# Graph attention kernel: which engine forms the third one-hot tile in the second layer

**Trace summary.** One profiled execution on the slowest core, in us unless ns is written; L12 is line 12 of the kernel. 1 busy time (PEld: TensorE's weight loads), 2 busy tenths in 40 slices (PEclk: granted clock), 3 DMA queues, 4 the chain that ended last, 5 costly groups with the idle time before them and its releaser, 6 DMA issues. The chain is left out here.

```text
span 2365.6 us, 36785 instructions
## 1 busy us (share of the span) xinstructions
PE 1691.1 (71%) x8687; PEld 1138.2 (48%) x8687; DVE 1809.9 (77%) x3765; ACT 1407.5 (59%) x5157; POOL 1005.2 (42%) x1068
## 2 busy tenths in 40 slices
PE   2874687877877767755999709677777777766198
PEld 0432455655555544353665505355555555544166
DVE  5977899999999976684542087799999999966731
ACT  1321499999999984241222113189999999982231
POOL 1322776767667620012000130477777777720012
PEclk9887799999999888557999959789999999988599
DMA  2101887888878751131333122577777777750031
GB/s 83 49 36 38 268 242 238 229 237 238 227 230 234 225 100 63 61 116 52 112 111 116 33 60 76 181 223 228 219 222 224 224 223 222 214 87 15 33 126 38
DMA packets 157865, 351.97 MB, mean 149 GB/s; under 512 B 32182, under 2 KB 67485, under 8 KB 157671
## 3 DMA queue, kind: packets, MB, share of 16 engines
q0 software_dynamic: 74048, 240.50, 34.8%
q1 hardware_dynamic: 83622, 109.22, 15.5%
HBM read 315.66 MB, written 33.95 MB: 148 GB/s over the span
## 5 line engine op out<-in xcount | busy, mean ns | idle before, releaser
L991 POOL DMA_INDIRECT L_att_ring<-kv_table,other_node x880 | 863.0, 981 | 471.2 <-issue 257.0
L1302 ACT ACTIVATE L_att_ring<-L_att_ring 128x64 f32<-128x64 f32 (+1 forms) x3520 | 803.3, 320 | 0.1
L1383 PE MATMUL L_att_pA<-L_att_ring,L_att_oh 128*128 128x260 f32 (+1 forms) x1760 | 499.8, 430 | 121.1 <-DVE L_att_ring L1150 61.3
L1383 PEld LDWEIGHTS L_att_pA<-L_att_ring,L_att_oh 128*128 128x128 f32 x1760 | 351.1, 213 | 220.0 <-issue 166.9
L1345 PE MATMUL L_att_pQ<-q_place,L_att_ohT 128*128 x2640 | 398.6, 295 | 52.9 <-issue 32.0
L1345 PEld LDWEIGHTS L_att_pQ<-q_place,L_att_ohT 128*128 128x128 bf16 x2640 | 251.2, 104 | 176.6 <-issue 115.1
L1057 DVE TENSOR_TENSOR L_att_ring<-L_att_pQ,L_att_ring 128x1024 f32<-128x1024 f32 x220 | 267.5, 1216 | 24.5 <-DMA L_att_ring<-kv_table,other_node 15.6
L1066 DVE TENSOR_REDUCE L_att_s<-L_att_ring 128x16 f32<-128x1024 f32 (+1 forms) x220 | 266.0, 1209 | 0.4
L1164 DVE TENSOR_TENSOR sums<-L_att_pA,sums 128x260 f32 (+1 forms) x440 | 185.9, 422 | 65.2 <-PE L_att_pA L1383 32.7
L1288 ACT ACTIVATE L_att_oh<-iota,low_of_node 128x128 f32<-128x128 f32 x664 | 209.6, 386 | 0.0
L2053 POOL DMA_INDIRECT combine_y<-expert_out,place x25 | 29.9, 1197 | 274.3 <-PEq L2048 267.0
(11 more groups left out here) (444 smaller groups left out, 2531.4 us busy)
## 6 DMA issues: line engine op xcount, KB each, us to landing
L_att_rows<-low_of_edge SPq DMA_DIRECT2D x112, 256.0 KB
moe_w<-in_L_ffn_w SPq DMA_DIRECT2D x16, 1024.0 KB, 8.6
L_att_rows<-type_of_edge SPq DMA_DIRECT2D x56, 256.0 KB
L_att_ring<-kv_table,other_node POOLq DMA_INDIRECT x880
kv_table<-L_qkv SPq DMA_DIRECT2D x52, 256.0 KB, 2.0
L_att_starts<-segment_starts SPq DMA_DIRECT2D x336, 4.0 KB
expert_in<-moe_zeros SPq DMA_DIRECT2D x8, 512.0 KB
moe_x<-expert_in SPq DMA_DIRECT2D x8, 512.0 KB, 8.9
```

Source lines behind the costliest of these rows:

```text
L991: nc.gpsimd.indirect_dma_start(out=ring[:, sl % RING, 0:2 * D], out_offset=None, in_=dram.kv, in_offset=bass.IndirectOffsetOnAxis(ap=c.oth ...
L1302: last = nc.scalar.activation(v, v, ACT.Copy, scale=ring[:, i, 2 * D + h:2 * D + h + 1])
L1383: last = nc.tensor.matmul(pA[gp % 2][:, :], oh[j][:, i, :], ring[:, gq % RQ * QUAD + i, D:2 * D + H], start=i % 2 == 0, stop=i % 2 == 1)
```

**Starting point.**

| | before |
|---|---|
| median of 3 runs | 2362.95 us |
| time of the profiled execution | 2367.44 us |
| its span | 2365.6 us |
| TensorE busy | 1691.1 us (71%) |
| VectorE busy | 1809.9 us (77%) |
| ScalarE busy | 1407.5 us (59%) |
| GpSimd busy | 1005.2 us (42%) |

**Task.**

```
x = x + _L1_gnn_ref(_layernorm(x), Wq, bq, Wk, bk, Wv, bv, Wo, bo, src, dst)

q, k, v = (h @ W + b).reshape(n, HD, HEADS)          # 8 heads of 32; q scaled
s = einsum('edh,edh->eh', q[rows], k[cols])
m = segment_max(s, rows);  e = exp(s - m[rows]);  z = segment_sum(e, rows)
out = segment_sum(e / z[rows] * v[cols], rows)
out.reshape(n, -1) @ Wo + bo
```

**Patch.** In the second layer the list of quads whose one-hot ScalarE forms becomes (0, 1, 2, 3). VectorE's `onehot(e, 2)`, one operation of 128x512, falls away in the 27 chunks that have a quad 2; ScalarE gets four Abs activations of 128x128 and one Relu of 128x512 for it, issued after the weights of quad 1 and before the one-hot and weights of quad 3. The first layer is as it was.

```diff
     SCALAR_WEIGHTS = (0, 1, 2, 3) if layer == 0 else (1, 3)
-    SCALAR_ONEHOTS = (0, 1, 3)
+    SCALAR_ONEHOTS = (0, 1, 3) if layer == 0 else (0, 1, 2, 3)
```

**Outcome.** The kernel now needs 0.79% more time.

The changed kernel takes 2379.2 us (median of 4 runs, 2377.08 to 2386.07) against 2362.84 us before: slower by 16.4 us, ratio 1.0079, 95% interval 1.0058 to 1.0101.

What follows compares the result with a forecast made beforehand. ScalarE was to become the engine setting the second layer's period: 0.4 to 0.6 us more a chunk over 27 chunks, 10.5 to 16 us, taken as 11.5 us, giving 2374.5 us, range 2367 to 2382.

Steps and rivals of the forecast that it cites:

- The costs of the two forms: Quad 2's one-hot, second layer: holds VectorE's queue 0.60 us, or ScalarE's 1.83 us as four Abs and a Relu.
- the sums of quad 2: TensorE's sums in the second layer: said to still wait for VectorE's weights, not the one-hot; little given back.
- the ends of the stage: Second layer's start: first exponents wait for VectorE anyway; little of the 10.5 to 16 us given back.
- counter-case: Second layer: VectorE, relieved 0.60 us a chunk, still sets most chunks; 16 us at most, 2360 us; faster 0.05, within 0.2% 0.10.

**Why the prediction was right in direction and too small in size.**

- **The main cause was named and is confirmed.** The prediction said that ScalarE was nearly as full as VectorE and that 1.83 us more a chunk would make it the engine that sets the period. Measured: 2379.2 us for 2362.84, ratio 1.0079 (1.0058 to 1.0101). With ScalarE's work added and VectorE's kept, the kernel took 2377.5 us; with the Relu left out, so that ScalarE got 1.3 us a chunk and not 1.83 while VectorE stayed relieved, it took 2363.4 us, no different from before. ScalarE's busy time in 400 us of the steady part rose from 372.9 to 393.6 us.
- **The costs of the two forms held.** 0.60 us of VectorE's queue against 1.83 us of ScalarE's were read before, and the trace after shows 1.83 us again. ScalarE's own chunk came out at 21.81 us, where 21.9 was said. The Trainium skill, "Perfetto Trace Analysis", section "Optimizing Scalar/DVE Operations", says that offloading to the scalar engine may make sense when VectorE is saturated. VectorE was, at 375.5 of 400 us, but so was ScalarE, at 372.9, and the same tile costs three times the queue time there.
- **The step that failed: what a chunk costs beyond ScalarE's work.** The prediction took 0.4 us a chunk, the least that ScalarE's work alone could cost, left 0.6 as the upper end, and gave 11.5 us in all. A chunk of the steady part became 0.74 us longer (21.46 to 22.20 us). The prediction looked at the sums of quad 2 alone and found them safe; the delayed ones are those of quad 3, whose weights now end 1.83 us later after the exponents. TensorE's gap ahead of them grew from 0.59 to 2.52 us; it ran at half its clock behind that and behind the next gap of 2.03 us, gave VectorE its queries 0.80 us and its sums 0.90 us late in every second chunk, and so left ScalarE waiting 0.6 us for diff every second time, though ScalarE is the full engine.
- **This is shown, and not only argued.** Of three repairs each took away a part: the same one-hot formed ahead of the exponents gave 2369.3 us (2363.5 before on the same chip) and chunks of 21.82 us; three constant matmuls in TensorE's gap ahead of the turned scores 2374.9 us (2365.5 before) and 21.89 us; TensorE's query product moved ahead of the delayed sums 2373.3 us (2365.5 before) and 21.89 us. Over 24 chunks the changed kernel takes 14.1 us more than before, and these three 6.4, 7.4 and 8.4 us more. So about half of the loss is ScalarE's work and the other half its place in the list.
- **Two errors of opposite sign, which is luck.** ScalarE's work alone cost 6 to 7 us in all (with the one-hot ahead of the exponents: 5.8 us by the medians, ratio 1.0029), less than the 10.5 to 16 us that the prediction gave it, and some of that is because the ends of the stage gave time back, which the prediction put at little. The place of the work cost the other 10 us, which the prediction put at nothing. The sum came out 5 us short and inside the range.
- **VectorE's relief was overrated.** The prediction counted 0.60 us a chunk, 16 us in all, for its counter-case. With the third one-hot on neither engine the kernel took 2358.3 us, only 5 us less than before: a wait of 0.24 us a chunk for VectorE's own rescaling, which the one-hot had covered, left 0.3 us of the 0.60. The counter-case was smaller than it was priced.

The main cause of the measured outcome: ScalarE, with 1.4 us of idle time in a chunk, got 1.83 us more and became the engine that sets the pace, which cost 6 to 7 of the 16 us; the late weights behind that work, through TensorE's gaps and clock, about doubled the loss in the steady part (14.1 us over 24 chunks, and 6.4 with the one-hot ahead of the exponents).

**What to carry to other kernels.**

Before moving work from a full engine, compare what it costs on the receiving engine with that engine's idle time in the same stretch: here 1.83 us against 1.4 us. Then follow what stands behind the moved work in the receiver's queue, since it is late by the full length, and see whether a third engine idles long enough to lose its clock; a place ahead of a wait (here ahead of the exponents) cost 10 us less than one in the middle, 2.4 of them at the ends of the stage. And count a relief only after looking at the instruction behind the removed one: it may have covered a dependency.

**What the runs showed of the hardware that was not expected.**

TensorE's clock switches inside one chunk of 22 us. In the changed kernel the granted clock behind idle gaps of 2.03 and 2.52 us was 0.50, and eight 128x264 matmuls took 3.86 us for 2.02; behind gaps of 0.84, 1.31 and 1.47 us, here and in the two kernels with a changed TensorE list, they ran at full rate.

The length of the gap doesn't decide it alone. In the kernel before, a gap of 2.30 us was followed by twelve such matmuls in 2.92 us, their full rate, and in the changed kernel a gap of 3.24 us by eight in 2.02 us, at the same place of the list where a gap of 2.52 us was followed by eight in 3.86 us. What decides is left open here.

With 0.83 us of useless matmuls added in each chunk the kernel took 2374.9 us, 9.4 us above the kernel before on the same chip, where the changed one was 16.4 us above it.
